# Attention and experts in one block of a decoder layer, with the experts' up weights split into halves on GpSimd during the attention's loop

## The chip, the cores and the metric

The kernel runs on one NeuronCore of a Trainium2 chip. The metric is device time in microseconds (us) of one execution, so lower is better. The engines are named PE (TensorE matmuls; PEld are its weight loads), DVE (VectorE), ACT (ScalarE), POOL (GpSimd) and SP (SyncE, which here issues the DMAs). Each engine runs its own instruction list in order and waits on semaphores for the others.

## The reference, cut to what matters

One decoder layer on 1,024 tokens (16 sequences of 64) of width 256, all in float32. It has three stages, and after each the residual sum is normalised over the width:

```
x = layernorm(x + gated_delta_rule_attention(x))          # 12 heads
x = layernorm(x + cross_and_self_attention(x, ctx))       # fp8-rounded inputs, 32 heads of 128
probs = softmax(x @ gate_w.T);  top 2 of 8 experts
h  = silu(x @ fc1.T) * (x @ fc2.T)                        # 8 experts of 176, one shared of 704
x = layernorm(x + sum_e gate_e * (h_e @ proj_e.T) + sigmoid(x @ shared_gate) * shared)
```

The 8 experts and the shared one are laid side by side: 2,112 hidden columns, in 6 chunks of 352 for each of fc1 and fc2 (the up weights), then 17 blocks of 128 rows of the down weights.

## The kernel before

Products are made in fp16 to float32 precision: a weight or an activation is scaled and cut into a high half (`hi`, the fp16 rounding) and a low half (`lo = scaled - hi`), and three products (hi*hi, hi*lo, lo*hi) are summed in PSUM. Somebody must cut the weights, which arrive from HBM as float32: ACT writes the high half, DVE or POOL the low half.

`stage1` (the first attention), `stage2` (the second) and `stage3` (the experts) each have a block of their own, with one function for each engine; at a block's end all engines meet. X holds the activations, 8 tiles of 128 tokens.

`stage2` has 32 units, 4 for each tile: a unit is 4 head groups of the self or the cross attention. `skewed_units` runs them as a software pipeline: in step n, the engines work on the scores of unit n, the projections of unit n+1 and the outputs of unit n-1. Eight units are written out, then five turns of a hardware loop with four units each, then four units and two steps more to drain. In a step:
- PE: scores (L1773), projections of the next unit (L1748), in the step after each tile's last unit the output projection of the tile before (L1803), products with the values (L1793), transposes (L1762, L1783);
- ACT: squares with sums (L1851), exp (L1887), affine copies (L1865), copies of V and of the transposed scores (L1896);
- POOL: the inverse deviations of three banks, an addition and a power each (L1923, L1924), then one multiplication of the scores by the inverse sums (L1942); once for each tile also L1946 and L1947;
- DVE: maximum, subtraction (L1994, L1996), three scalings that wait for POOL's powers (L1982), sum and reciprocal (L2001, L2003), the outputs out of PSUM (L2013) and their rounding to fp8 in five instructions on bf16 (`quantise`, L400 to L404). Once for each tile the residual sum and the norm (L2034 to L2043).

A step with the output projection (units 1, 5, 9, ...) is called a project step below.

`stage3` begins when the last tile is normalised and all engines have met. It transposes X, cuts it (L2286, L2360), makes the router's logits (L2214), the gates (L2367 to L2392), and cuts the weights in between: six up chunks on ACT (L2282) and DVE (L2355), the five down groups on ACT, then DVE (L2414, three of them) and POOL (L2332 and L2334, the other two). `skewed_tiles` then goes over 8 tiles: for chunk c of tile t an up product (L2227, 12 matmuls), ACT's silu (L2302), DVE's gating (L2405), and for tile t-1 transposes (L2236), the halves (L2308, L2420) and a down product (L2253). An up product of chunk c waits until DVE has gated chunk c-2, since there are two banks:

```python
def two_before(eng, s, t, k, per):
    if t.reg is not None or t.off * per + k - 1 > 0:
        eng.wait_ge(s.sem, t.value(per, k - 1))
```

The up weights are loaded by SP in stage 2 (L2109) as soon as the buffers of the attention's own weights are free: five of six chunks at once, the sixth and the down weights after the last unit's projections.

## Time and profile before

| | |
|---|---|
| median of 3 runs | 884.31 us (880.29 to 884.75) |
| the profiled execution | 887.27 us, span 885.3 us |
| busy: PE | 746.7 us (84%) |
| DVE | 657.8 us (74%) |
| ACT | 505.6 us (57%) |
| POOL | 362.2 us (41%) |
| mean granted PE clock | 0.911 |

The span is the time from the first to the last instruction of the profiled execution; 1.97 us lie around it. Stage 2 runs from about 360 to 709 us, stage 3 from there to the end. A clock of 1.00 in the rows is 2.4 GHz, 0.50 is 1.2 GHz.

### The profile page before, as it was taken

To read this page: it belongs to the slowest core of one execution; us is meant where nothing else is said; L and a number is where in the kernel's file an instruction comes from. 1 tells how busy PE (TensorE), PEld (TensorE's weight loads), DVE (VectorE), ACT (ScalarE), POOL (GpSimd) and SP (SyncE) were. 2 spreads that over 40 slices of the span, in tenths; PEclk is the share of its full clock that TensorE was granted. 3 is DMA by queue.
4 is the path that set the end of the run, shared out by engine and by line. 5 is a ranking of instruction groups with operands and counts; after the bars stand their busy time and mean duration, and the time that the engine had idled before them with its cause. 6 is when DMAs were issued, how large, how long until landed. Compare 5 with 4: busy or idle time off the path is not lost. (4 is left out here: it accounts for less than half of the span.)

```text
span 885.3 us, 19202 instructions
## 1 busy us (share of the span) xinstructions
PE 746.7 (84%) x6974; PEld 500.2 (56%) x6974; DVE 657.8 (74%) x1249; ACT 505.6 (57%) x1514; POOL 362.2 (41%) x423
## 2 busy tenths in 40 slices
PE   3698788789698995587889999999999559999996
PEld 1255455556475764254556565666656326777775
DVE  5979799578887847679998888888888576444443
ACT  4499666546268475577676767668676072223222
POOL 1945373254625255565654545554564012000000
PEclk9899999879867668788999999999999669999999
DMA  6021111410663500213400000000001300000000
GB/s 201 20 55 19 33 20 39 64 23 12 146 217 73 143 2 1 96 49 96 165 2 2 1 0 0 0 0 0 0 1 36 100 0 1 7 7 13 6 7 13
DMA packets 59266, 36.91 MB, mean 42 GB/s; under 512 B 41184, under 2 KB 50240, under 8 KB 59200
## 3 DMA queue, kind: packets, MB, share of 16 engines
q1 hardware_dynamic: 59200, 36.03, 14.8%
q8 instruction: 42, 0.69, 0.3%
q14 instruction: 24, 0.20, 0.1%
HBM read 30.99 MB, written 5.03 MB: 41 GB/s over the span
## 5 line engine op out<-in xcount | busy, mean ns | idle before, releaser
L1924 POOL TENSOR_TENSOR rq<-rq,mhalf 128x4 f32<-128x4 f32 x96 | 100.1, 1043 | 7.5
L1210 POOL TENSOR_TENSOR acc<-acc,far 128x488 f32<-128x488 f32 x54 | 58.0, 1076 | 100.5 <-DVE acc L1361 100.4
L1361 DVE SCALAR_TENSOR_TENSOR acc<-ring,cw,acc 128x504 f32<-128x504 f32 x108 | 79.1, 734 | 19.4 <-ACT far L999 18.2
L719 PE MATMUL ring<-region 128*128 128x512 f16 (+1 forms) x156 | 52.8, 354 | 23.8 <-DVE acc L1361 12.3
L998 ACT ACTIVATE acc<-ring,cw 128x512 f32<-128x512 f32 x54 | 36.9, 684 | 56.3 <-PE ring L721 55.5
L1923 POOL TENSOR_TENSOR rq<-ms,epsw 128x4 f32<-128x4 f32 x96 | 25.9, 270 | 101.2 <-ACT sq L1851 100.3
L2341 POOL TENSOR_TENSOR rs<-mv,eps 128x1 f32<-128x1 f32 x8 | 1.5, 191 | 139.7 <-DVE mv L2430 139.7
L1865 ACT ACTIVATE qT<-pjA,prm 128x512 f32<-128x512 f32 x32 | 24.9, 777 | 50.6 <-PE pjA L1762 50.6
L720 PE MATMUL ring<-region 128*128 128x512 f16 (+1 forms) x156 | 53.1, 354 | 0.0
L721 PE MATMUL ring<-region 128*128 128x512 f16 (+1 forms) x156 | 53.0, 354 | 0.0
L1942 POOL TENSOR_TENSOR sc<-sc,rc 128x512 f32<-128x512 f32 x32 | 33.4, 1044 | 25.6 <-DVE rc L2003 25.6
L880 PE MATMUL small<-woh 128*128 128x512 f16 x118 | 39.8, 488 | 4.6 <-DVE qe L1430 4.6
L1748 PE MATMUL pjA<-region,gs_xq 128*128 128x512 f16 x128 | 35.3, 401 | 9.2 <-PEq L596 9.2
L1406 DVE TENSOR_TENSOR Yt<-gs_xq,Ue 128x31 f32<-128x31 f32 (+15 forms) x93 | 41.6, 447 | 2.0
L1851 ACT ACTIVATE sq<-pjB 128x128 f32<-128x128 f32 x128 | 33.8, 281 | 15.7 <-PE pjB L1748 15.7
L2405 DVE SCALAR_TENSOR_TENSOR h<-h2b,gate,s 128x176 f32<-128x176 f32 (+1 forms) x40 | 16.0, 433 | 35.2 <-ACT s L2302 35.1
L2302 ACT ACTIVATE s<-h1a 128x352 f32<-128x352 f32 x24 | 11.1, 464 | 54.1 <-PE h2a L2227 54.0
L1773 PEld LDWEIGHTS scb<-kT,qT 128*64 128x64 f32 x1024 | 33.2, 140 | 15.3 <-ACT kT L1865 9.7
L2405 DVE SCALAR_TENSOR_TENSOR h<-h2a,gate,s 128x176 f32<-128x176 f32 (+1 forms) x40 | 16.0, 433 | 34.7 <-ACT s L2302 34.3
L2013 DVE TENSOR_TENSOR cat<-pv,rsm 128x512 bf16<-128x512 f32 x64 | 40.8, 679 | 1.1 <-PE pv L1793 1.1
L1410 DVE TENSOR_TENSOR gs_xq<-gs_xq,Yt 128x31 f32<-128x31 f32 (+15 forms) x93 | 39.8, 428 | 2.1
L719 PEld LDWEIGHTS ring<-region 128*128 128x128 f16 x156 | 17.0, 109 | 40.0 <-issue 25.3
(347 smaller groups left out, 2378.2 us busy)
## 6 DMA issues: line engine op xcount, KB each, us to landing
region<-in_wu SPq DMA_DIRECT2D x6, 704.0 KB, 6.4
region<-in_w SPq DMA_DIRECT2D x8, 512.0 KB, 4.7
region<-in_wproj SPq DMA_DIRECT2D x8, 512.0 KB, 5.4
gs_xq<-in_w SPq DMA_DIRECT2D x4, 640.0 KB, 5.5
kq<-in_w SPq DMA_DIRECT2D x4, 512.0 KB, 7.7
region<-in_wd SPq DMA_DIRECT2D x4, 512.0 KB, 7.0
ud_dram<-region SPq DMA_DIRECT2D x48, 32.0 KB, 1.7
Ue<-ud_dram SPq DMA_DIRECT2D x3, 512.0 KB, 3.6
```

Source lines behind the costliest of these rows:

```text
L719: pe.matmul(out, stat_h, mov_h, start=start, stop=False)
L720: pe.matmul(out, stat_h, mov_l, start=False, stop=False)
L721: return pe.matmul(out, stat_l, mov_h, start=False, stop=stop)
L880: pe.matmul(small[:], woh[:, 0, 0:P], woh[:, 0:2, :].rearrange("p g n -> p (g n)"), start=True, stop=True)
L998: act.activation(acc[:, n % 3], src[:], ACT.Copy, scale=cw[:, c, 3:4])
L1210: pool.tensor_tensor(a[:, :, 3:], a[:, :, 3:], f[:, :, 0:T - 3], ALU.add).then_inc(summed, 1)
L1361: i = v.scalar_tensor_tensor(dst, src, cw[:, c, 3 - tap:4 - tap], dst, ALU.mult, ALU.add)
L1406: last = ch.mark(v.tensor_tensor(y, Yn[:, 0:n, s:s + 1].broadcast_to([P, n, m]), Ue[:, s:s + 1, s + 1:].broadcast_to([P, n, m]), ALU.mult))
L1410: i = v.tensor_tensor(Yn[:, 0:n, s + 1:], Yn[:, 0:n, s + 1:], y, ALU.subtract)
L1748: i = pe.matmul(chunk_bank(c)[:], x, w, start=j == 0, stop=j == len(terms) - 1)
L1924: pool.tensor_tensor(rq[:, c], rq[:, c], mhalf[:], ALU.pow).then_inc(rq_done.sem, 1)
L2013: i = v.tensor_tensor(cat[:, 8 * u:8 * u + 8, b * T:(b + 1) * T], pv[b][:].rearrange("p (h s) -> p h s", s=T), over(rsm[:, 8 * u:8 * u + 8 ...
```

## The change

Stages 2 and 3 become one block, `stage23`, with one instruction list for each engine.

1. The up weights are cut within the attention's loop. Chunk c (c = 0 to 5) is cut during the four units of tile c+2. POOL multiplies by 64 in float32 (one half of the chunk, 128x704, in each of the tile's first two units), ACT rounds to fp16 (units two and three of the tile), and POOL subtracts (units three and four). DVE's six cuts are gone, ACT's six are now twelve smaller ones in the loop. The hardware loop is one turn shorter.
2. SP loads two up chunks into a buffer of their own right after the last loads of the output weights and the other four when the weight buffers are free. ACT and POOL wait for all six in the step of unit 7. The down weights are loaded once the projections of unit 29 are made.
3. At the attention's end the last unit is woven into stage 3. PE makes its scores, then transposes seven tiles of X, the logits of seven tiles, and begins with the up products of tile 0. The last two outputs are rounded by DVE within tile 0; the last tile's output projection stands in tile 1, its transposes at the end of tile 1 and its logits and gates in tile 2.
4. The down weights are all cut on ACT and POOL: five groups, each a scaling and a subtraction on POOL, instead of two of five.
5. PSUM banks of the attention are used again by the experts.

```diff
+                def up_low(n):
+
+                    c, raw, dst = (None,) * 3 if n is None else pieces(n)
+                    if c is None:
+                        return
+                    k = n.off % UN % KT
+                    if n.off % UN < KT:
+                        pool.tensor_tensor(raw[:, k], raw[:, k], wscale[:].broadcast_to([P, 2 * FC]), ALU.mult).then_inc(up_scaled.sem, 1)
+                    else:
+                        up_hi.wait(pool, c, k + 1)
+                        pool.tensor_tensor(dst[:, 1, k], raw[:, k], dst[:, 0, k], ALU.subtract).then_inc(up_lo.sem, 1)
...
+                def up_high(n):
+
+                    c, raw, dst = pieces(n)
+                    k = n.off % UN - 1
+                    if c is None or not 0 <= k < KT:
+                        return
+                    up_scaled.wait(act, c, k + 1)
+                    if k == 0:
+                        up_lo.wait(act, c, 2)
+                    act.activation(dst[:, 0, k], raw[:, k], ACT.Copy).then_inc(up_hi.sem, 1)
...
+                down_high(0)
+                x_high(0)
+                x_high(1)
+                sub_done.wait(act, LAST, 1)
+                act.activation(sc[:, LAST.parity], sc[:, LAST.parity], ACT.Exp, scale=QSCALE).then_inc(exp_done.sem, 1)
+                x_high(2)
+                x_high(3)
+                down_high(1)
+                gate_exps(0)
+                copy_p(LAST)
+                for g in range(2, NG3):
+                    down_high(g)
...
+                def down_low(g):
+                    b, m = 4 * g, min(4, NB3 - 4 * g)
+                    pool.wait_ge(s_dhi, g + 1)
+                    hi, lo = (w[:, b:b + m].rearrange("p n c -> p (n c)") for w in (wdh, wdl))
+                    w = draw[:, b * D:(b + m) * D]
+                    ch(pool.tensor_scalar(w, w, WS, None, ALU.mult))
+                    pool.tensor_tensor(lo, w, hi, ALU.subtract).then_inc(s_dlo, 1)
+
+                down_low(0)
+                unit(LAST.before(), LAST, None, None)
+                pool.memset(h3[:, :, FF:], 0.0).then_inc(s_zero, 1)
+                for g in range(1, NG3 - 1):
+                    down_low(g)
+                unit(None, None, None, Tile(NT - 1))
+                down_low(NG3 - 1)
...
+                scores(LAST)
+                for t in range(NT - 1):
+                    x_turn(t)
+                values(LAST.before())
+                pe.wait_ge(s_xl, 4)
+                pe.wait_ge(s_wr, 2)
+                sub_done.wait(pe, LAST, 1)
+                logits(range(NT - 1), scb, 0)
...
+                spread(LAST)
+                for i in range(4):
+                    x_low(i)
+                inv_sum(LAST)
+                gate_in(0)
+                gate_top(0)
+                gate_out(0)
...
+                        if first and (t.off, c) == (0, 1):
+                            quant_values(LAST.before())
+                        if first and (t.off, c) == (0, 3):
+                            quant_values(LAST)
```

`x_turn`, `x_high` and `x_low` transpose and cut a pair of tiles of X; `pieces` gives the raw chunk and its place as halves.

The first place is POOL's list at a project step of the attention's written-out end. Before, from the last power of a unit's banks on:

```order
L1924 TENSOR_TENSOR rq<-rq,mhalf 128x4
L1942 TENSOR_TENSOR sc<-sc,rc 128x512
L1946 TENSOR_TENSOR rs<-mv,spare 128x1
L1947 TENSOR_TENSOR rs<-rs,mhalf 128x1
L1923 TENSOR_TENSOR rq<-ms,epsw 128x4
```

The same place now:

```order
L2244 TENSOR_TENSOR rq<-rq,mhalf 128x4
L2262 TENSOR_TENSOR sc<-sc,rc 128x512
L2277 TENSOR_TENSOR up_raw<-up_raw,wscale 128x704
L2267 TENSOR_TENSOR rs<-mv,spare 128x1
L2268 TENSOR_TENSOR rs<-rs,mhalf 128x1
L2243 TENSOR_TENSOR rq<-ms,epsw 128x4
```

One instruction on 128x704 follows the multiplication of the scores in every unit from the third tile on.

The second place is POOL's list between the attention and the experts, now, after the last of the loop's cuts (`region` there is the down weights, raw and as low halves, and for L2280 the up weights):

```order
L2289 TENSOR_SCALAR region<-region 128x1024
L2290 TENSOR_TENSOR region<-region 128x1024
L2262 TENSOR_TENSOR sc<-sc,rc 128x512
L2280 TENSOR_TENSOR region<-up_raw,region 128x704
L2294 MEMSET region 128x2x64
L2289 TENSOR_SCALAR region<-region 128x1024
L2290 TENSOR_TENSOR region<-region 128x1024
```

The scores' last multiplication stands behind the first group of down weights. The last two rows come twice more, and the last tile's norm stands behind them; before, POOL had four such instructions in all, within tile 0 of the experts.

The third place is DVE's list in tile 0 of the experts. Before (`h` is the gated product, `wul` and `wdl` the low halves of up and down weights):

```order
L2405 SCALAR_TENSOR_TENSOR h<-h2a,gate,s 128x176 x2
L2355 SCALAR_TENSOR_TENSOR wul<-region,wuh 128x1408
L2405 SCALAR_TENSOR_TENSOR h<-h2b,gate,s 128x176 x2
L2414 SCALAR_TENSOR_TENSOR wdl<-region,gs_xq 128x1024
L2405 SCALAR_TENSOR_TENSOR h<-h2a,gate,s 128x176 x2
L2414 SCALAR_TENSOR_TENSOR wdl<-region,gs_xq 128x1024
L2405 SCALAR_TENSOR_TENSOR h<-h2b,gate,s 128x176 x2
L2414 SCALAR_TENSOR_TENSOR wdl<-region,gs_xq 128x1024
L2405 SCALAR_TENSOR_TENSOR h<-h2a,gate,s 128x352
```

Now (`region` is the gated product, `gs_xq` gates and silu):

```order
L2479 SCALAR_TENSOR_TENSOR region<-pjC,gs_xq 128x176 x2
L2479 SCALAR_TENSOR_TENSOR region<-vb,gs_xq 128x176 x2
L2375 TENSOR_TENSOR cat<-pv,rsm 128x8x64 x2
L400 TENSOR_SCALAR cat<-cat 128x1024
L401 TENSOR_SCALAR cmag<-cat 128x1024
L402 TENSOR_SCALAR cmag<-cmag 128x1024
L403 TENSOR_TENSOR cat<-cat,cmag 128x1024
L404 TENSOR_TENSOR cat<-cat,cmag 128x1024
L2479 SCALAR_TENSOR_TENSOR region<-pjC,gs_xq 128x176 x2
L2479 SCALAR_TENSOR_TENSOR region<-vb,gs_xq 128x176 x2
L2375 TENSOR_TENSOR cat<-pv,rsm 128x8x64 x2
```

Between the gatings of chunks 1 and 2, and again between 3 and 4, stands the rounding of an attention output, two instructions out of PSUM and five on bf16, in place of the cuts.

## Rows read from the trace of the kernel before

**Rows 1.** The page's head

```profile
span 885.3 us, 19202 instructions
```

**Rows 2.** Stretches, busy us by engine; its first line names the columns

```profile
core 0: us, PE busy (x) PEld busy (x) DVE busy (x) ACT busy (x) POOL busy (x), PEclk, DMA share, GB/s
...
620.00:658.60 38.60, 36.60 (x361) 24.32 (x359) 32.79 (x62) 27.65 (x120) 19.84 (x30) 1.00 0.00 0
...
709.00:742.40 33.40, 21.54 (x148) 12.59 (x149) 27.07 (x66) 18.85 (x29) 8.85 (x7) 0.74 0.00 1
742.40:865.00 122.60, 121.55 (x934) 93.18 (x933) 52.44 (x132) 35.52 (x74) 4.44 (x12) 1.00 0.02 7
```

**Rows 3.** Timeline of a loop step: start, length, instruction, [idle before <-releaser]

```profile
610.21 0.69 DVE L404 TENSOR_TENSOR cat<-cat,cmag 128x1024 bf16<-128x1024 bf16 x1
...
610.62 0.33 POOL L1923 TENSOR_TENSOR rq<-ms,epsw 128x4 f32<-128x4 f32 x1 [3.29 <-ACT sq L1851]
...
611.03 1.01 POOL L1924 TENSOR_TENSOR rq<-rq,mhalf 128x4 f32<-128x4 f32 x1
...
612.22 0.20 POOL L1923 TENSOR_TENSOR rq<-ms,epsw 128x4 f32<-128x4 f32 x1 [0.18 <-ACT sq L1851]
...
613.54 0.69 DVE L1982 TENSOR_TENSOR qn<-pjB,rq 128x512 f32<-128x512 f32 x1 [0.71 <-POOL rq L1924]
...
615.14 1.04 POOL L1942 TENSOR_TENSOR sc<-sc,rc 128x512 f32<-128x512 f32 x1 [0.38 <-DVE rc L2003]
...
616.94 0.43 DVE L400 TENSOR_SCALAR cat<-cat 128x1024 bf16<-128x1024 bf16 x1
```

**Rows 4.** Timeline of a project step

```profile
669.98 3.66 PE L1803 MATMUL ptb<-wp,cat 128*128 128x256 f16 x32
...
673.67 0.48 DVE L2034 SCALAR_TENSOR_TENSOR y<-ptb,pscale,X 128x256 f32<-128x256 f32 x1 [1.46 <-PE ptb L1803]
```

**Rows 5.** Timelines of POOL and DVE together; source view of L329

```profile
415.58 2.69 POOL L1908 TENSOR_TENSOR gs_xq<-uo_ln,rinsc 128x256 bf16<-128x256 f32 x4
...
416.30 0.75 DVE L400 TENSOR_SCALAR cat<-cat 128x1024 bf16<-128x1024 bf16 x1
...
308.22 3.90 POOL L283 TENSOR_TENSOR region<-region,wmean 128x1024 f32<-128x1024 f32 x2 [16.39 <-DVE wmean L277]
...
309.29 0.85 DVE L277 TENSOR_SCALAR wmean<-wmean 128x8 f32<-128x8 f32 x1
...
L329 POOL TENSOR_TENSOR region<-region x4: 2122/2124/2135, 254.7 to 315.4; 128x1024 f16<-128x1024 f32 x4
```

**Rows 6.** Timeline of the attention's end, DVE

```profile
688.26 0.68 DVE L1994 TENSOR_REDUCE mx<-scb 128x8 f32<-128x512 f32 x1
```

**Rows 7.** Source view of the logits; timelines of the experts' first tile

```profile
L2214 PE MATMUL yA<-wrh,uo_ln x32: 168/168/187, 720.3 to 721.6; 128*128 128x9 f16 x32
...
723.74 4.19 ACT L2282 ACTIVATE gs_xq<-region 128x1024 f16<-128x1024 f32 x5
...
727.80 2.78 POOL L2332 TENSOR_SCALAR region<-region 128x1024 f32<-128x1024 f32 x1 [18.39 <-ACT gs_xq L2282]
...
727.95 1.28 ACT L2302 ACT_TABLE_LOAD   x1
...
729.78 0.82 DVE L2392 TENSOR_SCALAR gate<-mx 128x8 f32<-128x8 f32 x1
730.64 0.40 DVE L2405 SCALAR_TENSOR_TENSOR h<-h2a,gate,s 128x176 f32<-128x176 f32 x1
...
740.64 0.31 PE L2227 MATMUL h1a<-wuh,uo_ln 128*128 128x352 f16 x1
...
743.75 0.68 DVE L2420 TENSOR_TENSOR gs_xq<-tA,gs_xq 128x512 f16<-128x512 f32 x1
```

**Rows 8.** Timelines of SP at the up weights' loads, of DVE at unit 7

```profile
421.84 2.83 SPq L2109 DMA_DIRECT2D region<-in_wu  x5
...
455.16 0.68 DVE L1994 TENSOR_REDUCE mx<-scb 128x8 f32<-128x512 f32 x1
```

More of the change, by code:

```diff
@@ new lines, in stage23, with small @@
+        hTh, hTl = (late(512).bitcast(F16).rearrange("p (q n) -> p q n", q=2) for _ in range(2))
+        h3 = late(2 * NB3 * P).rearrange("p (a n) -> p a n", a=2)
+        assert at <= cut.free + EARLY * KT * 512
+        small_at = 0
+        def small(words):
+            nonlocal small_at
+            small_at += words
+            return cut.gs_xq[:, small_at - words:small_at]
+        ob = small(2 * D).rearrange("p (a d) -> p a d", a=2)
+        s1 = small(2 * FC).rearrange("p (a n) -> p a n", a=2)
@@ new lines, in logits @@
+                def logits(tiles, bank, at):
+                    for t in tiles:
+                        tok = slice(t * P, (t + 1) * P)
+                        for k in range(KT):
+                            for j, (a, b) in enumerate(((x3h, wrh), (x3l, wrh), (x3h, wrl))):
+                                i = pe.matmul(bank[:, at + t * (E + 1):at + (t + 1) * (E + 1)], a[:, k, tok], b[:, k, :],
+                                              start=k == 0 and j == 0, stop=k == KT - 1 and j == 2)
+                    i.then_inc(s_lg, 1)
@@ new lines, in high, with front @@
+                def high(t, g):
+                    t_ready.wait(act, t, g + 1)
+                    two_before(act, down_done, t, g, NG3)
+                    q, n = (t.parity + g) % 2, min(4, NB3 - 4 * g) * P
+                    act.activation(hTh[:, q, 0:n], tb_[q][:, 0:n], ACT.Copy).then_inc(hi_done.sem, 1)
+                def front(t, tb):
+                    for c in range(NC3):
+                        if t is not None:
+                            silu(t, c)
+                        if tb is not None and c < NG3:
+                            high(tb, c)
+                        if t is not None and t.reg is None and (t.off, c) == (1, 5):
+                            x_high(4)
+                        if t is not None and t.reg is None and (t.off, c) == (2, 1):
+                            gate_exps(1)
```

648 lines of the change are left out of this document (306 added, 342 removed).

## The prediction

> **What bounds the kernel now.** I read the page first for the span [rows 1], then the stretches, then the timelines at the borders between them. The stretches show three regimes. In the attention's loop the clock is 1.00 and PE is busy 36.60 of 38.60 us, yet DVE (32.79) and ACT (27.65) are near it and POOL has 19.84: no engine alone is the limit, the steps are held by a chain through all [rows 2]. From 709.0 to 742.4 us PE works 21.54 of 33.40 us at a clock of 0.74: transposes, logits, gates and cuts of the weights. From 742.4 to 865 PE is busy 121.55 of 122.60 us: there the experts are bound by PE, and only PE work counts [rows 2].
>
> The first up product of tile 1 starts at 740.64 [rows 7]. From there on all is bound by PE, so I take this instant as the **anchor**: the change is worth what it moves the anchor forward, less the PE work that it puts behind it, less what the attention's loop becomes slower.
>
> **Term A, the anchor.** The last unit's DVE work begins at 688.26 [rows 6], and 52.4 us lie from there to the anchor. Now much of this leaves the path: six up cuts on ACT and DVE, the last tile's projection and norm, three of the down cuts. What remains, counted on the old time axis:
>
> 1. Unit 30's rounding ends later. POOL's subtraction delays it by about 0.7 (term C), and POOL's scaling of the first down group, released by ACT at about 688.1, can slip in before L404, for 0.9. So L1994 of the last unit starts at 689.9 instead of 688.26 and the scores are subtracted at 691.3 (two instructions of 0.68).
> 2. Four cuts of transposed X on DVE: three of 512 columns (0.68, the row of L2420 [rows 7]) and a narrower one, 2.5 in all: 693.8. The logits took from 720.3 to 721.6 and one matmul more for eight tiles [rows 7]; seven give 1.3: 695.1.
> 3. From the logits to ACT's exp about 1.2, as far as DVE isn't held. From there to the first gating DVE needed until 730.64, that is from 723.74, when ACT had done both exps, 6.9 us [rows 7]. This gives 703.2. ACT meanwhile copies the scores, makes the last three down cuts (2.5 of the 4.19 for five), loads the table (1.28) and computes two silus (0.46 each): about 702.6. Both ends are near each other, so neither is free.
> 4. Tile 0 on DVE: two chunks gated, 1.4; an attention output rounded, 4.1 (two of 0.68, three of 0.43, two of 0.69); two chunks gated; the second output, 4.1; then chunk 4, which the anchor waits for, 0.7. That is 11.7 without waits, hence 714.9.
> 5. Waits for POOL in there. POOL still has three groups of down weights: each a scaling (2.78) and a subtraction (2.13) [rows 5, 7], 14.7 us from about 697.8. DVE's rounding uses SBUF in the same way as the pairs in [rows 5] that wait. I charge one subtraction in full, 2.1, and twice the 0.9 that a scaling seems to hold: L2392, eight columns wide, took 0.82 under an L2332 of 2.78. Sum 3.9: 718.8.
>
> So the anchor moves from 740.64 to about 719, **-21.6**. If no wait of 5 occurs, and the gates come 1.5 earlier, it is -27; if POOL holds DVE at each of the ten rounding instructions, or PE runs tile 0 at half clock after its idle time (two chunks of 1.8 us would take 3.6 each, the stretch before 742.4 had 0.74), it is -17.
>
> **Term B, PE work behind the anchor.** The last tile's projection, 3.66 at full clock [rows 4], its transposes and logits, some 0.6: **+4.3**. Two table loads (1.28 each [rows 7]) appear around the last tile's exp in tile 2. They delay a silu, which PE needs two chunks later; in the PE-bound stretch ACT is busy 35.52 of 122.60 us and DVE 52.44 [rows 2], so I cost them and the second set of gates at nothing. Without that cover they would cost 2.6.
>
> **Term C, the loop.** In each of 24 steps POOL gets one instruction of 128x704. No row shows it. By width it lies between L1942 (512 columns, 1.04) [rows 3] and L283 (1024, 1.95 each) [rows 5], so 1.4, and 1.5 for the subtraction, whose form with fp16 took 2.12 for 1024 (L329 [rows 5]). POOL itself has room: after L1942 it idles over 3 us until the next squares [rows 3]. But L1942 ends at 616.18 and L400 starts at 616.94, so POOL would still be at it until about 617.6 or 617.7. DVE's L400 took 0.75 beside POOL's L1908 instead of 0.43, and L277, a 128x8 instruction, took 0.85 and ended at 310.14 beside an L283 that ended then too [rows 5]. So an instruction of DVE that meets POOL's waits for its end. The rounding is 0.5 to 0.8 late.
>
> What is late next? L404 ends at 610.90, and L1923, issued at 610.62, ends just after it [rows 3]: POOL's powers, for which DVE waits 0.71 at 613.54, hang on L404. If L404 is later, L1923 fits between L403 and L404, which saves 0.2, and the next L1923 had 0.18 of slack (it waited for ACT's squares [rows 3]). About 0.2 remains on the chain. The project step has no such meeting, and its DVE waits 1.46 for PE [rows 4], which absorbs what the step before it lost. Two steps in a tile pay, six tiles: 12 x 0.19 = **+2.3**. Below it is 0; above, with all of 0.75 in 18 steps, 13.5.
>
> The Trainium skill has this on the page SBUF — State Buffer, section "Who interferes with whom": DVE in a two-port mode, or with two inputs from SBUF, and GpSimd share a port pair, and whoever is first keeps it for the whole instruction. L277 beside L283 agrees. By that rule alone, with no slack behind it, the sum would have +13.5 in place of +2.3; by the slack in the rows it has +2.3.
>
> ACT's 12 cuts of 704 columns (some 0.75 each, from 4.19 for 4,352 columns [rows 7]) come after exp, in the project step and the one after. ACT is busy 72% of the loop [rows 2] and waits there for PE's transposes: nothing; if that cover is gone, 12 x 0.75 = 9.
>
> The loads cost nothing either. Of the six chunks, five were issued at 421.84 to 424.67 and unit 7's step starts at 455.16 [rows 8]; now only four come that late, against 30 us of room.
>
> **Sum.** 887.27 - 21.6 + 4.3 + 2.3 = 872.3 us against the profiled execution. That execution lies 2.96 above the median of the runs, so the forecast is 884.31 - 15.0 = **869.3 us**.
>
> **The rivals.**
> - *More gain* (0.18). POOL is passed without waits and the loop costs nothing: -27 + 4.3 = -22.7, or 862. For it: under L2332 with its 2.78 DVE's L2392 lost no more than 0.8, so a scaling doesn't hold DVE throughout. Against: ten rounding instructions fall into POOL's 14.7 us.
> - *Convoy at the border* (0.22). POOL's down weights, all on its own list and ahead of the last norm, hold DVE at every instruction: anchor at 724 or later, PE at half clock, -17 + 4.3 + 3 = -9.7, or 875. For it: item 5, and DVE is needed for every step there. Against: PE can run two chunks ahead.
> - *Slower: the port in the loop* (0.08). The time lost in each of 18 steps stays on the chain. Before the loop I have a gain of 17.3; the change is slower from 17.3 / 18 = 0.96 us a step on. The scaling form L2332 took 2.78 for 1024 columns; 704 at that rate take 1.9, which would delay L400 by about 1.1: 18 x 1.1 = 20, or 887. Against: the change uses the two-input form in the loop, which is quicker in the rows, and ACT's squares and the project step give slack.
> - *The cuts don't leave the path* (0.03), because a load or POOL is late and PE waits for the sixth chunk's low half in tile 0. POOL makes it right after the last scores' multiplication, at about 697, and chunk 5 is needed at about 716: room of 19 us. It would give no change.
>
> The likeliest case, 0.49, spans 865 to 873. Below it is the first rival, above it the second. The range that leaves out no more than 2 in 10 is 862 to 878. Its own bounds: -27 + 4.0 gives 861; -17 + 4.3 + 6 gives 877.6.
>
> A measurement of this kernel tells about 0.5% (4.4 us) from no change. Faster by more than that means below 879.9: the first two rivals, the likeliest case and nearly all between, 0.87. Within it 0.06, slower 0.07.
>
> **What would show it.** The attention's steps grow by at most 0.3 us each, L400 is longer than 0.43 in three of four steps and DVE's wait before L1982 shrinks from 0.71. Between the last scores and the gates there is no meeting of all engines. The first up product of tile 1 starts 19 us earlier, less what the loop lost included. In tile 0 the ten instructions L400 to L404 take 3.9 us more than their 5.3. Tile 1 has the projection of 3.7 and takes 4 us more than the tiles after it, which are as before. I am wrong if the steps grow by a microsecond, if DVE's gates end after 707, or if a tile of the experts from the second on waits for ACT or DVE.

## The result, and the profile after

The changed kernel takes 860.7 us, the median of 4 runs (859.9 to 861.7), against 883.5 for the kernel before on the same chip: ratio 0.975, 95% interval 0.972 to 0.978. That is 22.8 us less. The forecast was 869.3, or 15.0 less, with a range of 862 to 878; the measured time lies 1.3 us below the range. The profiled execution took 861.65 us, its span is 859.9.

The head of the page after, with the busy time by engine:

```profile
span 859.9 us, 19160 instructions
...
PE 731.1 (85%) x6974; PEld 486.8 (57%) x6974; DVE 656.9 (76%) x1251; ACT 508.7 (59%) x1521; POOL 411.8 (48%) x452
```

The stretches of the changed kernel, as in [rows 2]: from unit 8 to unit 30, from unit 31 to the first up product of tile 1 (the anchor), tile 1, tile 2:

```profile
core 0: us, PE busy (x) PEld busy (x) DVE busy (x) ACT busy (x) POOL busy (x), PEclk, DMA share, GB/s
...
458.40:674.00 215.60, 205.14 (x1997) 135.83 (x1995) 190.70 (x340) 159.80 (x671) 144.78 (x188) 1.00 0.04 11
...
684.50:710.80 26.30, 17.64 (x143) 10.83 (x140) 23.32 (x68) 9.44 (x17) 21.07 (x11) 0.87 0.00 1
710.80:732.70 21.90, 21.90 (x175) 17.42 (x176) 7.73 (x20) 5.15 (x11) 2.27 (x4) 1.00 0.01 1
732.70:751.60 18.90, 18.50 (x149) 14.12 (x147) 10.52 (x38) 8.26 (x17) 0.78 (x2) 1.00 0.02 8
```

The border, 26.3 us from unit 31 to the anchor, was 52.4 before. DVE is busy 23.32 us of it, POOL 21.07, and PE's clock is 0.87. Tile 1 is PE from end to end.

The two traces are best compared between the same places of the program: the start of DVE's maximum of a unit (L1994 before, L2356 after) and the start of an up product. All numbers below are such starts, in us.

| | before | after | difference | forecast |
|---|---|---|---|---|
| start to unit 0 (the first attention) | 372.3 | 366.7 | -5.6 | 0 |
| unit 8 to unit 30 | 215.14 | 215.61 | +0.5 | +2.3 (term C) |
| unit 30 to unit 31 | 9.12 | 10.50 | +1.4 | in term A, +1.6 |
| unit 31 to the anchor | 52.38 | 26.26 | -26.1 | term A with the line above: -21.6 |
| tile 1 | 18.16 | 21.89 | +3.7 | +3.7 (term B) |
| tile 2 | 18.34 | 18.93 | +0.6 | +0.6 (term B) |
| tiles 3 to 6 | 74.34 | 74.41 | +0.1 | 0 |

From unit 8 to the start of tile 7 that is 387.5 before and 367.6 after: the change is worth 19.9 us. The 5.6 us ahead of unit 0 lie in code that the change doesn't touch; e1 and e5 are about them.

What the loop shows. First the timeline of a step of the changed kernel, POOL and DVE (start, length, instruction, idle time before it and releaser), which answers to [rows 3]:

```profile
601.04 1.05 POOL L2262 TENSOR_TENSOR sc<-sc,rc 128x512 f32<-128x512 f32 x1 [0.34 <-DVE rc L2365]
...
602.05 1.52 POOL L2280 TENSOR_TENSOR region<-region  x1
602.85 1.00 DVE L400 TENSOR_SCALAR cat<-cat 128x1024 bf16<-128x1024 bf16 x1
...
605.54 0.69 DVE L404 TENSOR_TENSOR cat<-cat,cmag 128x1024 bf16<-128x1024 bf16 x1
...
608.39 0.69 DVE L2344 TENSOR_TENSOR qn<-pjB,rq 128x512 f32<-128x512 f32 x1 [0.24 <-POOL rq L2244]
```

Then two groups of DVE instructions from unit 8 to unit 30, by line and shape (busy us, mean ns | idle time before and its releaser), of the kernel before:

```profile
L1982 DVE TENSOR_TENSOR qn<-pjB,rq 128x512 f32<-128x512 f32 x22 | 15.2, 692 | 15.8 <-POOL rq L1924 15.8
...
L400 DVE TENSOR_SCALAR cat<-cat 128x1024 bf16<-128x1024 bf16 x22 | 9.4, 427 | 0.8
```

and of the changed kernel:

```profile
L400 DVE TENSOR_SCALAR cat<-cat 128x1024 bf16<-128x1024 bf16 x22 | 17.9, 813 | 0.8
...
L2344 DVE TENSOR_TENSOR qn<-pjB,rq 128x512 f32<-128x512 f32 x22 | 15.2, 692 | 8.2 <-POOL rq L2244 8.1
```

The subtraction runs until 603.57, and L400, which starts in it, takes 1.00 instead of 0.43. Over 22 units L400 takes 8.5 us longer, and DVE's wait before the second scaling is 7.6 shorter: 15.8 to 8.2. The delay is nearly all absorbed there, and 0.5 us is left in the whole stretch. Single steps moved more than that: from unit 14 to 15 it takes 9.69 instead of 9.12, from unit 13 to 14, a project step, 11.41 instead of 11.79.

What the border shows. The changed kernel's timeline from the last gate instructions to the anchor:

```profile
691.67 2.77 POOL L2289 TENSOR_SCALAR region<-region 128x1024 f32<-128x1024 f32 x1
...
693.96 0.22 DVE L2453 TENSOR_TENSOR gs_xq<-gs_xq 128x56 f32<-128x56 f32 x1
...
694.52 2.12 POOL L2290 TENSOR_TENSOR region<-region 128x1024 f16<-128x1024 f32 x1
694.54 0.20 DVE L2457 RECIPROCAL gs_xq<-gs_xq 128x7 f32<-128x7 f32 x1
694.78 1.89 DVE L2458 TENSOR_SCALAR gs_xq<-gs_xq 128x7 f32<-128x7 f32 x1
696.15 1.28 ACT L2196 ACT_TABLE_LOAD   x1
...
698.04 0.71 DVE L2479 SCALAR_TENSOR_TENSOR region<-pjC,gs_xq 128x176 f32<-128x176 f32 x2 [1.37 <-ACT gs_xq L2196]
...
699.47 2.12 POOL L2290 TENSOR_TENSOR region<-region 128x1024 f16<-128x1024 f32 x1
...
700.60 1.27 DVE L400 TENSOR_SCALAR cat<-cat 128x1024 bf16<-128x1024 bf16 x1
701.53 1.81 PE L2017 MATMUL pjB<-region,uo_ln 128*128 128x352 f16 x6
701.55 2.94 POOL L2289 TENSOR_SCALAR region<-region 128x1024 f32<-128x1024 f32 x1
701.90 1.14 DVE L401 TENSOR_SCALAR cmag<-cat 128x1024 uint16<-128x1024 uint16 x1
...
703.54 0.69 DVE L403 TENSOR_TENSOR cat<-cat,cmag 128x1024 bf16<-128x1024 bf16 x1
...
710.77 1.07 PE L2017 MATMUL pjA<-region,uo_ln 128*128 128x352 f16 x6 [1.39 <-DVE region L2479]
```

L2458, seven columns wide, takes 1.89 us: it ends with POOL's subtraction. It costs nothing, since DVE then waits 1.37 for ACT's silu all the same. L400 loses 0.85 to the end of a subtraction (until 701.59), L401 0.71 to the scaling behind it, though it ends at 703.04 and the scaling at 704.49. L403 passes beside the same scaling in its usual 0.69. The other eight rounding instructions lose nothing: those of the second output start at 707.42, when POOL's third group has ended (706.94). PE, which was idle for 3.7 us until 698.81, then makes two halves of up products at half clock (1.96 and 1.81 us for six matmuls instead of 1.06, the granted clock 0.51 from 699.8 to 703.1), while DVE rounds; what that costs was not taken apart.

### The profile page after: what moved, and what is told of

Its sections match the earlier page's. It is cut to its first block, busy times and chain, and to the rows that moved or that the text cites. A ratio compares the mean times of both kernels' runs of the same rounds, so it can differ in the third digit from the quotient of the medians.

```text
span 859.9 us, 19160 instructions
## 1 busy us (share of the span) xinstructions
PE 731.1 (85%) x6974; PEld 486.8 (57%) x6974; DVE 656.9 (76%) x1251; ACT 508.7 (59%) x1521; POOL 411.8 (48%) x452
## 4 chain that ended last, share of the span: by engine, by line
PE 32%; DVE 12%; ACT 5%; POOL 4%; issue 4%; DVEq 0%; POOLq 0%; ACTq 0%
POOL rq L2244 3%; DVE qn L2344 3%; PE ptb L1955 3%; PE ptb L2042 3%; PE scb L2042 2%; PE scb L1925 2%; PE pjB L1900 2%; PE pv L1945 2%; PE pjC L1914 2%; PE vb L1900 2%; PE pjC L1900 2%; PE pjA L2017 2%; PE pjC L2017 2%; PE pjA L1900 2%; ACT sq L2100 2%
## 5 line engine op out<-in xcount | busy, mean ns | idle before, releaser
L2244 POOL TENSOR_TENSOR rq<-rq,mhalf 128x4 f32<-128x4 f32 x96 | 107.0, 1114 | 7.5
L1361 DVE SCALAR_TENSOR_TENSOR acc<-ring,cw,acc 128x504 f32<-128x504 f32 x108 | 79.1, 734 | 21.3 <-ACT far L999 19.9
L719 PE MATMUL ring<-region 128*128 128x512 f16 (+1 forms) x156 | 54.1, 362 | 25.4 <-DVE acc L1361 13.9
L2243 POOL TENSOR_TENSOR rq<-ms,epsw 128x4 f32<-128x4 f32 x96 | 22.7, 236 | 75.3 <-ACT sq L2100 74.6
L720 PE MATMUL ring<-region 128*128 128x512 f16 (+1 forms) x156 | 54.0, 360 | 0.0
L721 PE MATMUL ring<-region 128*128 128x512 f16 (+1 forms) x156 | 53.9, 360 | 0.0
L2479 DVE SCALAR_TENSOR_TENSOR region<-pjC,gs_xq 128x176 f32<-128x176 f32 (+1 forms) x40 | 16.0, 433 | 38.9 <-ACT gs_xq L2196 38.5
L2196 ACT ACTIVATE gs_xq<-pjA 128x352 f32<-128x352 f32 x24 | 11.1, 464 | 57.1 <-PE pjC L2017 57.1
L2375 DVE TENSOR_TENSOR cat<-pv,rsm 128x512 bf16<-128x512 f32 x64 | 40.8, 680 | 0.0
L2479 DVE SCALAR_TENSOR_TENSOR region<-vb,gs_xq 128x176 f32<-128x176 f32 (+1 forms) x40 | 16.1, 432 | 31.7 <-ACT gs_xq L2196 31.6
## 6 DMA issues: line engine op xcount, KB each, us to landing
region<-in_w SPq DMA_DIRECT2D x8, 512.0 KB, 4.8
region<-in_wproj SPq DMA_DIRECT2D x8, 512.0 KB, 5.8
kq<-in_w SPq DMA_DIRECT2D x4, 512.0 KB, 7.8
region<-in_wd SPq DMA_DIRECT2D x4, 512.0 KB, 5.6
Ue<-ud_dram SPq DMA_DIRECT2D x3, 512.0 KB, 3.3
```

The costliest lines, as they stand in the source:

```text
L719: pe.matmul(out, stat_h, mov_h, start=start, stop=False)
L720: pe.matmul(out, stat_h, mov_l, start=False, stop=False)
L721: return pe.matmul(out, stat_l, mov_h, start=False, stop=stop)
L1361: i = v.scalar_tensor_tensor(dst, src, cw[:, c, 3 - tap:4 - tap], dst, ALU.mult, ALU.add)
L2244: pool.tensor_tensor(rq[:, c], rq[:, c], mhalf[:], ALU.pow).then_inc(rq_done.sem, 1)
L2375: i = v.tensor_tensor(cat[:, 8 * u:8 * u + 8, b * T:(b + 1) * T], pv[b][:].rearrange("p (h s) -> p h s", s=T), over(rsm[:, 8 * u:8 * u + 8 ...
```

## The experiments

For each kernel, from its profile: the time between the same places, and the time that the ten rounding instructions L400 to L404 of tile 0 took above their own 5.33 ("port waits", as nearly all of it is beside a POOL instruction). The first column is the median of its timed runs.

| | median | 8 to 30 | 30 to 31 | 31 to anchor | tile 1 | 8 to tile 7 | first gating after unit 31 | port waits |
|---|---|---|---|---|---|---|---|---|
| before | 883.5 | 215.1 | 9.1 | 52.4 | 18.2 | 387.5 | | |
| after | 860.7 | 215.6 | 10.5 | 26.3 | 21.9 | 367.6 | 13.5 | 1.6 |
| e1 after again | 861.6 | 215.6 | 10.5 | 26.3 | 21.9 | 367.6 | 14.1 | 1.1 |
| e2 POOL narrow | 860.4 | 214.7 | 9.1 | 28.3 | 21.9 | 367.3 | 14.0 | 3.1 |
| e3 POOL twice | 869.1 | 223.0 | 11.7 | 26.3 | 21.9 | 376.3 | 13.9 | 1.2 |
| e4 down low narrow | 860.8 | 215.5 | 9.8 | 25.5 | 21.9 | 365.9 | 13.5 | 0.0 |
| e5 before again | 880.7 | 215.0 | 9.1 | 52.4 | 18.2 | 387.3 | | |
| e6 before, no up cuts | 873.8 | 215.1 | 9.1 | 44.8 | 18.2 | 379.9 | | |
| e7 quants later | 865.7 | 215.5 | 10.5 | 25.3 | 26.3 | 370.9 | 13.1 | 0.1 |
| e8 POOL down later | 868.6 | 215.6 | 9.8 | 31.8 | 24.7 | 375.2 | 19.5 | 0.0 |
| e9 round behind | 862.8 | 215.6 | 10.5 | 25.3 | 23.2 | 367.9 | 13.1 | 0.2 |
| e10 form only | 866.7 | 215.5 | 11.4 | 31.4 | 21.9 | 373.5 | 19.5 | 0.0 |
| e11 order only | 866.0 | 215.5 | 9.8 | 29.3 | 23.6 | 371.4 | 13.1 | 5.0 |
| e12 DVE down | 861.0 | 215.6 | 10.5 | 25.4 | 21.9 | 366.7 | 13.4 | 0.0 |

The column "8 to tile 7" repeats to 0.2 us for the same kernel (before and e5, after and e1), where the medians move by 1 to 3 us: below it is the one that I go by. The last two columns repeat only to about half a microsecond (13.5 and 14.1, 1.6 and 1.1 for the changed kernel), so less than that is not read from them.

**e1 and e5, both kernels again, with no edit.**

> The changed kernel once more. The first attention, up to the last attention's unit 0, has the same code in both kernels, yet it ended 5.6 us earlier in the profile of the changed kernel (366.7 against 372.3 us). Theory V (the clock granted in that stage varies from execution to execution): unit 0 may start anywhere from 366 to 373 us, and the time lies within 859.5 to 864. Rival S (the stage is faster in the changed kernel for good, by its place in memory or its code): unit 0 starts at 366.7 again to within 0.5. Both expect a median of 860.7 within 1.

> The kernel before, once more with a profile. Theory V (TensorE's clock in the first attention varies between executions, and the profiled execution of before had a bad draw): unit 0 starts anywhere from 358 to 373 us, most likely earlier than 372.3, and from unit 0 to the end it takes 513.1 us as before, within 1.5. Rival S (the first attention is slower in the kernel before for good): unit 0 starts at 372.3 within 1.

e1 is 0.977 of the kernel before (0.973 to 0.981), 861.6 against 881.7: 20.1 us less, not 22.8. e5, the kernel before against itself, is 1.003 (0.999 to 1.007), at 880.7 us with 10 runs; the executions of the kernel before beside it lie from 869.4 to 887.4. Unit 0 starts at 366.6 in e1, 369.5 in e5, and 358.4 in e4. e1 alone fits the rival S as well as theory V; e5 contradicts S, which wanted 372.3 within 1, and takes 512.0 us from unit 0 to the end, as V expected. The stretch 250 to 300 us with the clock, one row of each kernel, before:

```profile
250.00:300.00 50.00, 44.73 (x584) 32.38 (x582) 43.07 (x74) 35.17 (x99) 18.52 (x8) 0.68 0.45 116
```

e5, the same program:

```profile
250.00:300.00 50.00, 39.42 (x686) 28.13 (x683) 44.78 (x75) 38.75 (x114) 19.00 (x9) 0.85 0.54 145
```

after:

```profile
250.00:300.00 50.00, 40.95 (x693) 28.64 (x691) 45.38 (x78) 36.49 (x105) 18.37 (x8) 0.83 0.53 140
```

and e4:

```profile
250.00:300.00 50.00, 40.00 (x751) 28.36 (x747) 48.07 (x80) 37.77 (x103) 19.03 (x9) 0.90 0.45 121
```

The clock of this stretch was 0.68 and 0.85 in two executions of one program. The order of the four rows is not that of unit 0 in every place; over all the time up to unit 0 it is: the mean granted clock was 0.85 before (unit 0 at 372.3), 0.86 in e5 and e11 (369.5, 369.3), 0.87 after and in e1 (366.7, 366.6), 0.88 in e2 and e8 (364.0, 363.1) and 0.90 in e4 (358.4). So the 5.6 us are mostly of that one execution: theory V. That they go with the clock is shown; that nothing else differed between the executions is not. In three profiles of the kernel before or e6 unit 0 starts at 366.0 to 372.3, in eleven with the changed program at 358.4 to 369.3, median 365.4. The two overlap; whether a microsecond or two of it belongs to the changed program stays open.

**e2, POOL's instructions in the loop cut down.** Left out are the scaling and the low halves of the up weights.

```diff
-pool.tensor_tensor(raw[:, k], raw[:, k], wscale[:].broadcast_to([P, 2 * FC]), ALU.mult)
+pool.tensor_tensor(raw[:, k, 0:8], raw[:, k, 0:8], wscale[:].broadcast_to([P, 8]), ALU.mult)
-pool.tensor_tensor(dst[:, 1, k], raw[:, k], dst[:, 0, k], ALU.subtract)
+pool.tensor_tensor(dst[:, 1, k, 0:8], raw[:, k, 0:8], dst[:, 0, k, 0:8], ALU.subtract)
```

> GpSimd's 24 instructions on 128x704 in the attention's loop are cut down to 8 columns each; the up products read the high half in place of the low one, with as many matmuls. Left out: the scaling and the low halves of the up weights. Theory T (a step had the slack for them, what is lost per tile is 0.1 us): units 8 to 30 take 215.1 us as before the change, and the kernel is faster than the changed one by 0.5 to 1. Rival (the instructions do cost the 2.3 us forecast or more, and the step got it back elsewhere through the new order): units 8 to 30 take 213 or less, kernel faster by 2.3 or more.

Units 8 to 30 take 214.7 instead of 215.6: the 22 instructions in that stretch cost 0.9 us. That is theory T for the loop. The up products read the high half twice, which leaves their number as it was. In the groups by line and shape of that kernel L400 is at 427 ns again, and the wait before the second scaling is back:

```profile
L2344 DVE TENSOR_TENSOR qn<-pjB,rq 128x512 f32<-128x512 f32 x22 | 15.2, 691 | 15.9 <-POOL rq L2244 15.9
...
L400 DVE TENSOR_SCALAR cat<-cat 128x1024 bf16<-128x1024 bf16 x22 | 9.4, 426 | 0.8
```

Unit 31 comes another 1.4 us earlier after unit 30: L400 of unit 30 takes 0.43 instead of 1.08, and L404 0.69 instead of 1.41, since it now starts ahead of the first scaling of the down weights. Yet from unit 8 to tile 7 it is only 0.3 us shorter, less than the 0.5 to 1 of theory T, since the border became 2.0 longer. POOL's list now meets DVE's at other places, as the timeline of its tile 0 shows:

```profile
696.97 1.23 DVE L402 TENSOR_SCALAR cmag<-cmag 128x1024 bf16<-128x1024 bf16 x1
698.00 2.18 POOL L2290 TENSOR_TENSOR region<-region 128x1024 f16<-128x1024 f32 x1
698.24 2.50 DVE L403 TENSOR_TENSOR cat<-cat,cmag 128x1024 bf16<-128x1024 bf16 x1
```

L403 takes 2.50 instead of 0.69, and the ten rounding instructions lose 3.1 us instead of 1.6. That I hadn't expected.

**e3, the loop's instruction twice** in three of every four steps, as its text says.

```diff
+pool.tensor_tensor(dst[:, 1, k], raw[:, k], wscale[:].broadcast_to([P, 2 * FC]), ALU.mult)
 pool.tensor_tensor(raw[:, k], raw[:, k], wscale[:].broadcast_to([P, 2 * FC]), ALU.mult).then_inc(up_scaled.sem, 1)
...
+if k == 0:
+    pool.tensor_tensor(dst[:, 1, 1], raw[:, k], dst[:, 0, k], ALU.subtract)
 pool.tensor_tensor(dst[:, 1, k], raw[:, k], dst[:, 0, k], ALU.subtract).then_inc(up_lo.sem, 1)
```

> In three of every four steps GpSimd's instruction on 128x704 is made twice (the second result is overwritten or the same), so 18 more in all, of 1.36 us (scaling) and 1.52 (subtraction). Theory T (the slack behind the scores' multiplication is GpSimd's 3.3 us of idle time until the next squares, of which one instruction uses 1.4): two still end before the squares, only DVE's L400 to L404 are held longer; the loop grows by 0 to 0.5 us in each of the 18, that is up to 9, and I take 4. Rival (the shared port holds DVE for each instruction's length and that stands on the chain): 0.96 or more in each, 17 to 26 us.

The groups by line and shape again, units 8 to 30:

```profile
L401 DVE TENSOR_SCALAR cmag<-cat 128x1024 uint16<-128x1024 uint16 x22 | 21.7, 984 | 0.8
L400 DVE TENSOR_SCALAR cat<-cat 128x1024 bf16<-128x1024 bf16 x22 | 17.8, 811 | 0.8
...
L2347 DVE TENSOR_TENSOR qn<-pjB,rq 128x512 f32<-128x512 f32 x22 | 15.1, 686 | 7.6 <-POOL rq L2244 7.5
```

The second instruction holds L401: 21.7 us instead of 9.4 in all. DVE's wait before the second scaling stays at 7.6, where the first left it, and of the 12.3 us 7.4 are found in the time: 0.4 for each of the 17 added instructions in the stretch, nearer to T's upper end than to the 4 us I took, and less than the rival's 0.96. The first instruction was nearly free and the second is not.

**e4, POOL's down weights cut down.** Left out are nearly all of the scaling and of the low halves of the down weights.

```diff
-ch(pool.tensor_scalar(w, w, WS, None, ALU.mult))
-pool.tensor_tensor(lo, w, hi, ALU.subtract).then_inc(s_dlo, 1)
+ch(pool.tensor_scalar(w[:, 0:8], w[:, 0:8], WS, None, ALU.mult))
+pool.tensor_tensor(lo[:, 0:8], w[:, 0:8], hi[:, 0:8], ALU.subtract).then_inc(s_dlo, 1)
```

> GpSimd's ten instructions on the down weights between attention and experts are cut down to 8 columns; left out is nearly all of the scaling and of the low halves of the down weights. Theory T (DVE waits for GpSimd there for 1.6 us in tile 0 and once for 1.2 at the last scores' multiplication, and only part is on the path to the first up product of tile 1): the anchor moves forward by 1 to 2.5 us, and the kernel is faster than the changed one by as much. Rival (convoy: GpSimd's port also slows the rest, and the forecast's 3.9 was right but hidden under faster neighbours): the anchor moves by 3.5 or more. Second rival (the clock of TensorE alone sets tile 0): it moves by less than 0.5.

Unit 31 comes 0.7 earlier and the anchor another 0.8. So all of POOL's down weights cost 1.5 us on the path, of which 0.8 answer to item 5's 3.9: theory T by the traces; the medians (860.8 against 860.7 and 861.6) can't tell. The port waits are gone, but not all of them were on the path: DVE now waits for ACT instead, ahead of the gating of chunk 3 (timeline):

```profile
696.14 0.71 DVE L2479 SCALAR_TENSOR_TENSOR region<-vb,gs_xq 128x176 f32<-128x176 f32 x2 [0.75 <-ACT gs_xq L2196]
```

**e6, the kernel before without its up cuts.** Left out are the up weights' halves; POOL sets them to zero once, and DVE's cut is gone.

```diff
-dst, src = wuh[:, n].rearrange("p k n -> p (k n)"), raw[:, n]
+dst, src = top[:, n, 0:1], wr32[:, 0, 0:1]
```

> The kernel before without its six up cuts between attention and experts: DVE's six of 1.62 us are gone, ACT's six of 1.37 are cut down to one column, and GpSimd sets the halves to zero once in their place. Left out: the up weights' halves. It tells how much of the anchor's 24.7 us is the cuts and how much the weaving of the last unit and tile into the experts. Theory T (both matter): DVE's 9.7 us lie between the norm and the anchor, but the transposes hold DVE partly: the anchor moves forward by 6 to 9.5, and 15 to 19 are the weaving's. Rival (the cuts were hidden behind TensorE's transposes and the clock): 3 or less. Rival (the cuts held it all, ACT's too): 13 or more.

The anchor comes 7.6 us earlier, and the time is 0.992 (0.989 to 0.995) of before. Theory T: of the 24.7 us from unit 30 to the anchor the up cuts account for 7.6. The rest, 17.1, is by difference what else the change does at the border; no run takes that apart.

**e7, both roundings later.** PE's last products with the values move behind chunk 5 too (first edit).

```diff
-if first and (t.off, c) == (0, 3):
+if first and (t.off, c) == (0, 5):
     values(LAST)
...
-if first and (t.off, c) == (0, 1):
+if first and (t.off, c) == (0, 3):
     quant_values(LAST.before())
-if first and (t.off, c) == (0, 3):
+if first and (t.off, c) == (0, 4):
     quant_values(LAST)
```

> In the changed kernel, DVE rounds the two last attention outputs between the gatings of chunks 3 and 4 and of chunks 4 and 5 of tile 0, instead of between 1 and 2 and between 3 and 4; TensorE's last products with the values stand behind chunk 5. Theory T (DVE's list sets tile 0, so an up product that depends on a gating ahead of the rounding starts earlier): chunks 4 and 5 start 4 us earlier, the first up product of tile 1 3 to 4 earlier, but the second rounding now stands before the gating of chunk 5, for which chunk 1 of tile 1 waits; net 1 to 2.5 us faster than the changed kernel. Rival (only the order changes, DVE's work up to tile 1's chunk 1 is the same): 0 to 0.5.

Neither theory: by the traces 3.4 us slower than the changed kernel, by the medians 4 to 5 (0.984 of before, 0.976 to 0.991). The anchor comes only 1.0 earlier, and tile 1 takes 26.3 instead of 21.9. The timeline of PE in its tile 1:

```profile
713.86 0.66 PE L2026 MATMUL pv<-identity,region 128*128 128x128 f32 x4 [2.56 <-DVE region L2479]
714.35 1.10 PE L2017 MATMUL pjB<-region,uo_ln 128*128 128x352 f16 x6
715.25 1.97 PE L2017 MATMUL vb<-region,uo_ln 128*128 128x352 f16 x6
```

The transposes of tile 0's products wait for the gating of its last chunk, which now stands behind the second rounding; PE stands still for 2.56 us, and the second product behind that takes 1.97 for six matmuls instead of 1.06, at half clock (0.50). The anchor is a good measure only as long as what stands behind it on PE doesn't wait for DVE.

**e9, the second rounding behind the last gating,** to take that wait away:

```diff
-if first and (t.off, c) == (0, 3):
+if first and (t.off, c) == (0, 5):
     quant_values(LAST)
...
+if t.reg is None and t.off == 0 and g == 0:
+    y_done.wait(pe, LAST, 1)
```

The first rounding stands after chunk 3 and PE's last products with the values behind chunk 5, as in e7.

> In the changed kernel DVE rounds the last two attention outputs after the gating of chunk 3 and after that of chunk 5 of tile 0, so that all gatings of tile 0 but those of chunks 4 and 5 stand ahead of any rounding, and none stands behind the second; TensorE's transposes of tile 0's chunks wait only until DVE has read the second output out of PSUM. In e7_quants_later the transposes waited for the gating of chunk 5, which stood behind the second rounding, and TensorE then ran at half clock for 4 us. Theory T (that wait was what made e7_quants_later slow; DVE's list up to the anchor is what sets the border): from unit 31 to the first up product of tile 1 it takes 21 to 23 us instead of 26.3, tile 1 takes 22 to 24 instead of 21.9, and from unit 0 to tile 2 it is 2 to 4 us less than in the changed kernel. Rival (TensorE and the clock set tile 0, the place of the rounding is worth nothing): less than 1.

Tile 1 is at 23.2 instead of e7's 26.3, so the wait was most of e7's loss. But the anchor moved 1.0 and not 3 to 5, and from unit 8 to tile 7 it takes 0.3 more than the changed kernel: the rival. Moving the rounding is worth nothing here: DVE idles 3.6 and 1.1 us ahead of the gatings of chunks 2 and 3 instead, while PE, after 3.7 us of rest, makes chunk 2 at half clock (timeline of tile 0, PE):

```profile
697.06 1.84 PE L2017 MATMUL pjA<-region,uo_ln 128*128 128x352 f16 x6 [3.71 <-DVE region L2481]
698.69 1.96 PE L2017 MATMUL pjC<-region,uo_ln 128*128 128x352 f16 x6
```

**e8, POOL's down weights later and in another form,** with the edit of e7.

```diff
-down_low(0)
 unit(LAST.before(), LAST, None, None)
...
-for g in range(1, NG3 - 1):
+for g in range(NG3 - 1):
     down_low(g)
...
-ch(pool.tensor_scalar(w, w, WS, None, ALU.mult))
+ch(pool.tensor_tensor(w, w, wscale[:].broadcast_to([P, m * D]), ALU.mult))
```

> The edit of e7_quants_later, and on GpSimd: the first group of down weights stands behind the last multiplication of the scores and the last up cut instead of ahead of them, and the down weights' scaling is done with two inputs as in the loop (by width 1.98 us instead of 2.77). Theory T: DVE's L404 of unit 30 takes 0.69 again, unit 31 starts 0.7 earlier; GpSimd's five groups take 4.1 each; with the gain of e7_quants_later 1.5 to 3.5 us faster than the changed kernel. Rival (GpSimd's work now lies longer beside DVE's rounding, and DVE waits for the port in every rounding instruction, 2 to 4 us): no faster than the changed one.

8 us slower than the changed kernel. The rival had the sign but not the place: the rounding has no port waits at all, and the first gating comes at 19.5 us after unit 31 instead of 13.5. e10 and e11 take its two edits apart.

**e10, the form alone** (the last two lines of that diff).

> The changed kernel with one edit: GpSimd scales the down weights by an instruction with two inputs, as in the loop, instead of one input and a constant. In e8_pool_down_later it took 1.89 us instead of 2.77, and small DVE instructions of the gates took 1.9 to 2.2 beside it and beside the subtractions. Theory F (the form does it: beside the one-input scaling DVE gets through, beside the two-input one it waits until its end): the first gating comes later than 13.5 us after unit 31, by 1.5 or more, and the anchor with it, although GpSimd is done earlier. Rival O (the order does it: e8 was slow because GpSimd's chain lay 5 us later, beside the gates): the first gating stays within 1 us of 13.5, and the anchor comes 0 to 1 us earlier.

The timeline of its gates, POOL and DVE:

```profile
692.96 2.21 POOL L2290 TENSOR_TENSOR region<-region 128x1024 f16<-128x1024 f32 x1
...
693.10 2.15 DVE L2452 TENSOR_TENSOR gs_xq<-iota,gs_xq 128x56 f32<-128x56 f32 x1
695.13 1.89 POOL L2289 TENSOR_TENSOR region<-region,wscale 128x1024 f32<-128x1024 f32 x1
695.28 1.81 DVE L2453 TENSOR_TENSOR gs_xq<-gs_xq 128x56 f32<-128x56 f32 x1
697.10 2.12 POOL L2290 TENSOR_TENSOR region<-region 128x1024 f16<-128x1024 f32 x1
697.13 2.17 DVE L2454 SCALAR_TENSOR_TENSOR gs_xq<-gs_xq 128x56 f32<-128x56 f32 x1
...
699.22 1.88 DVE L2456 TENSOR_SCALAR gs_xq<-gs_xq 128x7 f32<-128x7 f32 x1
...
701.37 1.93 DVE L2458 TENSOR_SCALAR gs_xq<-gs_xq 128x7 f32<-128x7 f32 x1
703.34 0.71 DVE L2479 SCALAR_TENSOR_TENSOR region<-pjC,gs_xq 128x176 f32<-128x176 f32 x2
```

Five instructions of 0.2 us take 1.8 to 2.2 each, one for one with POOL's: each ends with POOL's instruction, and by the time that the next one starts POOL has begun another. From unit 31 to the anchor it takes 5.2 us more, unit 31 itself comes 0.8 later (L404 of unit 30 takes 2.27 beside the first scaling), and from unit 8 to tile 7 it is 5.9 more, though POOL's work got shorter. Theory F, as far as the gates go. That DVE always gets through beside the one-input form is too much said, though: in e2, with that form, L2452 took 1.08 beside a scaling.

**e11, the order alone** (the other lines, without the form).

> The changed kernel with the other edit of e8_pool_down_later alone: the first group of down weights stands behind the last multiplication of the scores and the last up cut, with the one-input scaling. Theory F (the form): unit 31 starts 0.7 us earlier after unit 30, the gates meet the same kinds of instructions as in the changed kernel, and the first gating comes within 1 us of 13.5 us after unit 31. Rival O (the order): the first gating comes 3 to 6 us later, as in e8_pool_down_later, where it came at 19.5.

Unit 31 comes 0.7 earlier and the first gating at 13.1: theory F again. But from there on it is slower than the changed kernel: the anchor is 3.0 later and tile 1 takes 1.7 more. POOL's work now lies beside both roundings, which lose 5.0 us (L400 1.75, L401 1.14, then 0.80, L402 1.23, L403 2.48), and PE's next two products take 3.6 us (1.60 and 1.97) at a clock of 0.65 and 0.50. So the order counts too, at another place, which neither theory had said. What tile 1 lost was not taken apart.

**e12, a version with less of it.** POOL keeps the first group of down weights, DVE cuts the other four in tile 1, one instruction each.

```diff
-for g in range(1, NG3 - 1):
-    down_low(g)
 unit(None, None, None, Tile(NT - 1))
-down_low(NG3 - 1)
...
+if first and t.off == 1 and c < NG3 - 1:
+    cut_down(c + 1)
```

> The changed kernel with four of the five groups of down weights cut by DVE in tile 1, in one instruction each on unscaled weights, behind the halves of each group of tile 0; GpSimd keeps the first group alone. Nothing is left out. Theory T (DVE waits for GpSimd between attention and experts, while it is busy 7.7 of 21.9 us in tile 1, where TensorE sets the time): L2458 takes 0.2 instead of 1.89 and L400 and L401 0.43 each, as in e4_down_low_narrow; from unit 31 to the first up product of tile 1 it takes 25.5 us instead of 26.3; the four cuts, 1.21 each in the kernel before, stay beside TensorE and tile 1 stays at 21.9; unit 31 still starts 10.5 after unit 30, as the first group stays. So 0.8 us faster than the changed kernel by the trace, and no more than that can be told by the times. Rival (a cut of 1.21 ahead of a gating makes TensorE wait in tile 1): tile 1 takes 23 or more and the kernel is slower than the changed one.

The source view of the new cuts (shortest, median and longest in ns, first and last start):

```profile
L2485 DVE SCALAR_TENSOR_TENSOR region<-region x4: 415/1214/1217, 711.9 to 724.7; 128x1024 f16<-128x1024 f32 x3, 128x256 f16<-128x256 f32 x1
```

By the trace 0.9 us less than the changed kernel (366.7 against 367.6), 0.8 of it ahead of the anchor, with tile 1 unchanged at 21.9: theory T. The ratio to before is 0.980 (0.975 to 0.985), 861.0 us; the times can't tell it from the changed kernel.

## Why the prediction was wrong

The direction and the order of the terms held, and so did the kind of wait that each was charged for. The size did not: -19.9 by the traces instead of -15.0, and the level it was counted from was too high.

- **Term A, item 5, failed.** I charged 3.9 us for waits for POOL in tile 0: a subtraction in full, 2.1, and twice 0.9 for a scaling. The two roundings lost 1.6 us in the changed kernel (1.1 in e1), and taking all of POOL's down weights away moved the anchor by 0.8 (e4). The kind of wait was there: L400 and L2458 waited for the end of a subtraction, and L401 lost 0.71 to a scaling. But only the last part of a subtraction fell on the rounding, and the second rounding met nothing. What I could not know from the trace before is which DVE instruction is ready at which moment: in e11 the same POOL work costs the rounding 5.0, in e2 3.1, and in e10 the gates lose 9 us to it. 3.9 lies between such orders, but is no forecast of this one. Nor had I asked what a wait hides behind: L2458's 1.7 us fell into a wait for ACT.
- **L2392 was misread**, for item 5 and for the first rival. It ended at 730.60 and the scaling at 730.58, so it was held to the scaling's end, and lost no more only because it started late. What shows that a scaling doesn't hold DVE throughout stood in other rows of the trace before, beside the same scaling, which starts at 727.80:

```profile
727.85 1.06 DVE L2386 TENSOR_TENSOR m<-iota,idf 128x64 f32<-128x64 f32 x1
728.95 0.22 DVE L2387 TENSOR_TENSOR m<-m 128x64 f32<-128x64 f32 x1
```

- **Item 4** was sized at 11.7. From the first gating to the anchor it took 12.7 with 1.6 of port waits, so 11.2: 0.5 too much. Items 1 to 3 came out: without what the loop lost, unit 31 at 689.6 on the old axis (forecast 689.9) and the first gating at 703.2 (703.2). In item 3 I had both ends near each other; ACT was the later one. Items 4 and 5 together are 2.9 of the 4.9 us, term C is 1.8, and 0.2 is 718.8 rounded to 719.
- **Term C was mis-sized**, +2.3 forecast, +0.5 measured (0.9 against e2). L400 was longer in three of four steps, at 0.81 to 1.09 instead of 0.43, and DVE's wait shrank from 0.71 to 0.24 in the step shown, as forecast; but I let 0.19 of each step through in 12 steps, and the wait took up nearly all. e3 shows that it was then used up: the next instruction costs 0.4 each. In step 30 to 31 there was no such slack: L400 and L404 lost 1.4 together, and unit 31 came as much later. The Trainium skill's page "SBUF — State Buffer", section "Who interferes with whom", has DVE and GpSimd exclude each other on a shared port pair for a whole instruction; e10's five rows agree. The rule by itself had 13.5 us for the loop; the loop's 0.5 shows that the slack decides.
- **Term B held**: +3.7 in tile 1 and +0.6 in tile 2, 4.3 in all, with no further loss in the tiles behind.
- **The level failed.** I took 884.31, the median of three runs, as the kernel's time, and all outside the change as equal. In later runs the kernel before had medians of 880.7 to 881.7. With 4.9 from the terms, 3.7 remain of the 8.6 us between 869.3 and 860.7, and the lower level is 2.6 to 3.6 of them. The profiles have most of such a difference ahead of unit 0 (372.3 us before, 369.5 in e5), in the first attention, whose length goes with the clock granted; where the runs without a profile have it is not shown. The range was drawn from the terms alone and had nothing for it.
- The rival "more gain" (POOL passed without waits, nothing in the loop), 862 us, is nearest in time, partly by luck: its -22.7 is 2.8 more than the traces' -19.9, and the lower level makes up for it. "Convoy at the border" did not happen here, but e10 shows that it was one edit away.

## What to carry to other kernels

Where two engines share a port, count the slack behind the instruction that is held, and see whether it is used up: the first added instruction cost 0.04 us (0.9 over 22), the next 0.4 (7.4 over 17). On a path of many short instructions the price depends on which meets which, so it needs a range over orders, and long instructions of the other engine are best kept off such a path (e12) or in a form that lets it through. And a level from three runs can be off by as much as a term of the sum.

## What the runs showed of the hardware

- A GpSimd multiplication of 128x1024 by a constant (one input) took 2.77 us, the same one with two inputs 1.89. In the changed kernel small DVE instructions with two inputs passed beside the first (L2453, 0.22), and in e10 they waited for the end of the second (1.81). The slower form was the better one there, by 5.9 us from unit 8 to tile 7 (e10). It is no rule for every moment: L2386, which started 0.05 us after a one-input scaling, took 1.06 (0.22 in e6, where no scaling lies beside it), and L2387 behind it, under the same scaling, 0.22. The section "Who interferes with whom" of the Trainium skill's page "SBUF — State Buffer" has a DVE instruction with two inputs in SBUF contend with any GpSimd instruction that reads SBUF; L2386's 1.06 agrees in kind, L2453's 0.22 and L2387's 0.22 differ from it, and here the measurement decides. Wide rounding instructions lost 0.4 to 0.8 to the one-input form as well.
- DVE instructions that read one input from PSUM (L2375, L2479 on 176 columns) took 0.67 to 0.69 and 0.39 to 0.40 all through the changed kernel, beside POOL's instructions too.
- TensorE's clock in a stage where it waits often was granted differently in executions of the same program, 0.68 and 0.85 over 250 to 300 us. Up to unit 0 the mean was 0.85 and 0.86 in those two, and unit 0 came 2.8 us apart; over all profiles it went from 0.85 to 0.90, and unit 0 from 372.3 to 358.4.
